# Weighted sums of a four-layer graph network: part of a product moved from GpSimd to VectorE, and wider steps in the first layer

**Profile.** How to read it: one execution, slowest core, us unless ns; L and a number is a source line. 1 busy time by engine, 2 the same in 40 slices (tenths; PEclk the granted TensorE clock), 3 DMA queues, 4 the chain that set the end, 5 groups by cost and what they waited for, 6 DMA issues and landing times. The chain is left out here.

```text
span 10955.0 us, 100838 instructions
## 1 busy us (share of the span) xinstructions
PE 4345.9 (40%) x23880; PEld 2592.7 (24%) x23880; DVE 6308.8 (58%) x15298; ACT 2813.3 (26%) x5842; POOL 7843.6 (72%) x7620
## 2 busy tenths in 40 slices
PE   2556773000233233310001899999991111111142
PEld 2445552000222222210001333333330111111121
DVE  7998883063455555527973899999981111111154
ACT  0001221041011010112760666666660000000043
POOL 3777777767677777775987777777757777777726
PEclk9999999999999999999999999999995555555575
DMA  6623443142222222232651222222211111111154
GB/s 244 194 28 88 110 111 61 22 142 72 64 66 63 68 66 63 66 142 85 237 209 34 35 41 41 39 40 39 39 33 25 36 37 34 37 37 37 33 188 139
DMA packets 797993, 862.30 MB, mean 79 GB/s; under 512 B 570324, under 2 KB 682717, under 8 KB 781051
## 3 DMA queue, kind: packets, MB, share of 16 engines
q1 hardware_dynamic: 532106, 481.66, 15.1%
q0 software_dynamic: 231360, 145.15, 7.7%
q10 hardware_dynamic: 34320, 233.60, 5.8%
HBM read 472.16 MB, written 399.63 MB: 80 GB/s over the span
## 5 line engine op out<-in xcount | busy, mean ns | idle before, releaser
L505 POOL DMA_INDIRECT net_g_st<-tab,net_g_ix x1568 | 1648.0, 1051 | 521.0 <-issue 497.5
L505 POOL DMA_INDIRECT sort_g_st<-table_rows,sort_g_ix x1568 | 1479.5, 944 | 636.6 <-issue 510.3
L1245 POOL DMA_INDIRECT perm<-pm_buf,pm_ix x1568 | 1520.6, 970 | 526.9 <-issue 496.3
L505 POOL DMA_INDIRECT z_g_st<-tabB,z_g_ix x1568 | 1481.6, 945 | 513.1 <-issue 499.2
L1485 DVE TENSOR_TENSOR net_pr<-net_pp,net_hk 128x1024 f32<-128x1024 f32 x1176 | 1412.7, 1214 | 179.7 <-PE net_pp L1591 109.5
L1882 DVE TENSOR_TENSOR_SCAN z_a<-keep_s,z_a 128x28 f32<-128x28 f32 x1760 | 317.9, 259 | 1602.7 <-DMA z_a<-fill_s 1602.6
L452 PE MATMUL pm_rk_look<-pm_rk_run_sb,pm_rk_oh_hi_t 98*128 98x128 f32 x1568 | 571.4, 488 | 1170.3 <-DVE pm_rk_before L409 1155.1
L1906 PE MATMUL z_pz<-ident,z_g_st 128*128 128x128 f32 x784 | 235.4, 399 | 1797.9 <-DMA z_g_st<-tabB,z_g_ix 1797.9
L1591 PE MATMUL net_pp<-net_fT,wall 32*128 32x512 f32 x4704 | 896.7, 643 | 32.1 <-DVE net_pr L1485 30.1
L1600 PE MATMUL net_py<-net_pr,sel 128*32 128x512 f32 x4704 | 765.5, 613 | 0.7 <-ACT net_o L1741 0.7
L452 PEld LDWEIGHTS pm_rk_look<-pm_rk_run_sb,pm_rk_oh_hi_t 98*128 98x128 f32 x1568 | 411.3, 323 | 1250.8 <-DVE pm_rk_before L409 1249.2
(11 more groups left out here) (452 smaller groups left out, 11934.4 us busy)
## 6 DMA issues: line engine op xcount, KB each, us to landing
rowsS<-ws_row SPq DMA_DIRECT2D x56, 1848.0 KB
fill_d<-sort_zero ACTq DMA_DIRECT2D x17, 3136.0 KB
sort_rk_krow<-key_rows ACTq DMA_DIRECT2D x56, 896.0 KB
pm_rk_krow<-key_rows ACTq DMA_DIRECT2D x56, 896.0 KB
unpack_in<-perm SPq DMA_DIRECT2D x8, 3724.0 KB
ws_in<-perm SPq DMA_DIRECT2D x56, 532.0 KB
fill_s<-sort_zero ACTq DMA_DIRECT2D x9, 3136.0 KB
pm_in<-fill_d SPq DMA_DIRECT2D x56, 504.0 KB
```

Of the source, the lines that this page charges most:

```text
L505: g.indirect_dma_start(S.st[k][:, j, :], None, S.table, bass.IndirectOffsetOnAxis(ap=S.ix[k][:, j:j + 1], axis=0)).then_inc(S.s_rows[k], 16)
L1245: g.indirect_dma_start(out, bass.IndirectOffsetOnAxis(ap=ix[k][:, j:j + 1], axis=0), buf[k][:, j, :], None).then_inc(s_put[k], 16)
```

**Timings so far.**

| what | value |
| --- | --- |
| time, median of 3 runs (lowest to highest) | 10984.23 us (10982.67 to 10997.06) |
| the profiled execution's own time / its span | 10956.76 us / 10955.0 us |
| GpSimd product for one head, 896 elements a partition, median, x280 | 2.54 us in ws1, 2.53 us in ws0 |
| GpSimd copy of the weights, median, x56 each | 0.28 us in ws1, 0.21 us in ws0 |
| VectorE scan of one head, 957 elements, median, x280 | 2.13 us |
| VectorE copy of the carry, shortest / median / longest of both phases, x112 | 0.20 / 1.38 / 2.60 us |
| ScalarE turn-back in ws0, one instruction of 924 elements | 1.87 us |
| idle time of GpSimd ended by the load of ws0, x54 | 102.2 us |
| DMA bytes in ws0 (2311 to 2525 us) and in ws1 (5093 to 5690 us) | 53.0 MB and 135.3 MB |

**Computes.**

```python
# layer 0
ex = jnp.exp(e - m[dst])
denom = jax.ops.segment_sum(ex, dst, num_segments=N)
alpha = ex / denom[dst]
out = jax.ops.segment_sum(h[src] * alpha[:, None], dst, num_segments=N)
...
# layer 1, four heads
e = jnp.exp(e - seg_max.T[:, src])
seg_sum = jax.ops.segment_sum(e.T, src, num_segments=n)
att = e / seg_sum.T[:, src]
msg = att[:, :, None] * hp[:, dst, :]
agg = jax.vmap(lambda m: jax.ops.segment_sum(m, src, num_segments=n))(msg)
out = agg.mean(axis=0) + bias
```

**Patch.** In ws1 GpSimd leaves out the upper 16 of the 32 features of the fourth head. ScalarE copies those features of the loaded rows, turned to feature order, into a PSUM tile, and VectorE multiplies them by the weights. In ws0 a stage has 56 columns (28 stages), and the one scan, now too long for the PSUM tile of `keep`, is made as two of 17 and 16 features. In both phases the carry is no longer a copy: it is an addition of the zero column of `keep`, which lies in PSUM. The input tiles are four, each with a semaphore of its own.

```diff
-    CH, WO, F1, NBUF = SG, W * (D + 1), D + 1, 4
+    CH, WO, F1, NBUF = SG if W == HEADS else 2 * SG, W * (D + 1), D + 1, 4
...
+    runs = [(w * F1, (w + 1) * F1) for w in range(W)] if W == HEADS else [(0, F1 // 2 + 1), (F1 // 2 + 1, F1)]
+    KF = runs[0][1]
...
-        inp = [ph.sb(f"in{k}", [P, CH, Win]) for k in range(2)]
+        inp = [ph.sb(f"in{j}", [P, CH, Win]) for j in range(NBUF)]
...
+        turned = [ph.ps(f"turned{k}", [P, D // 2, CH]) for k in range(2)] if W == HEADS else None
...
                         for h in range(W):
-                            g.tensor_tensor(acc[j][:, h * D:(h + 1) * D, 1:], inp[k][:, :, 0:D].rearrange("p c d -> p d c"),
-                                            ex[:, h, bass.ds(t * CH, CH)].unsqueeze(1).to_broadcast([P, D, CH]), ALU.mult).then_inc(s_terms, 1)
+                            d = D if h < HEADS - 1 else D // 2
+                            g.tensor_tensor(acc[j][:, h * D:h * D + d, 1:], inp[j][:, :, 0:d].rearrange("p c d -> p d c"),
+                                            ex[:, h, bass.ds(t * CH, CH)].unsqueeze(1).to_broadcast([P, d, CH]), ALU.mult).then_inc(s_terms, 1)
...
-                        v.wait_ge(s_terms, per * t + 3 * per)
-                        st.did(v.tensor_copy(acc[j][:, :, 0], acc[j - 1][:, :, CH]))
+                        if W == HEADS:
+
+                            v.wait_ge(s_tu, t + NBUF + 1)
+                            v.wait_ge(s_row[k], i * 2 + j // 2 + 1)
+                            st.did(v.tensor_tensor(acc[j][:, W * D - D // 2:W * D, 1:], turned[k][:],
+                                                   ex[:, W - 1, bass.ds(t * CH, CH)].unsqueeze(1).to_broadcast([P, D // 2, CH]), ALU.mult))
+                        v.wait_ge(s_terms, per * t + (NBUF + 1) * per)
                         v.wait_ge(s_keep, t + 1)
+                        st.did(v.tensor_tensor(acc[j][:, :, 0], acc[j - 1][:, :, CH], keep[k][:, 0, 0:1].to_broadcast([P, WO]), ALU.add))
                         st.settle()
...
+                        for f0, f1 in runs:
+                            x = acc[j][:, f0:f1, :].rearrange("p f c -> p (f c)")
+                            st.did(v.tensor_tensor_scan(x, keep[k][:, 0:f1 - f0, :].rearrange("p f c -> p (f c)"), x, 0.0, ALU.mult, ALU.add))
...
+                def turn_rows(i, j):
+
+                    k, t = j % 2, i * NBUF + j
+                    act.wait_ge(s_in[j], 16 * i + 16)
+                    act.nop(nofuse=True)
+                    act.wait_ge(s_acc, t + 2)
+                    act.nop(nofuse=True)
+                    act.copy(turned[k][:], inp[j][:, :, D // 2:D].rearrange("p c d -> p d c")).then_inc(s_tu, 1)
```

More of the change, by code:

```diff
@@ L1051, in weighted_sums @@
 def weighted_sums(nc, K, name, O, rows, Win, ex, W, out):
-    CH, WO, F1, NBUF = SG, W * (D + 1), D + 1, 4
+    CH, WO, F1, NBUF = SG if W == HEADS else 2 * SG, W * (D + 1), D + 1, 4
     per = W + 1
-    quads = STAGES // NBUF
+    stages = EC // CH
+    quads = stages // NBUF
+    runs = [(w * F1, (w + 1) * F1) for w in range(W)] if W == HEADS else [(0, F1 // 2 + 1), (F1 // 2 + 1, F1)]
+    KF = runs[0][1]
     with phase(nc, name) as ph:
-        inp = [ph.sb(f"in{k}", [P, CH, Win]) for k in range(2)]
+        inp = [ph.sb(f"in{j}", [P, CH, Win]) for j in range(NBUF)]
         acc = [ph.sb(f"acc{k}", [P, WO, CH + 1]) for k in range(NBUF)]
         row = [ph.sb(f"row{k}", [P, CH, WO]) for k in range(2)]
-        keep = [ph.ps(f"keep{k}", [P, F1, CH + 1]) for k in range(2)]
-        s_in, s_row, s_out = ([ph.sem(f"{x}{k}") for k in range(2)] for x in ("in", "row", "out"))
+        keep = [ph.ps(f"keep{k}", [P, KF, CH + 1]) for k in range(2)]
+        turned = [ph.ps(f"turned{k}", [P, D // 2, CH]) for k in range(2)] if W == HEADS else None
+        s_tu = ph.sem("tu")
+        s_row, s_out = ([ph.sem(f"{x}{k}") for k in range(2)] for x in ("row", "out"))
+        s_in = [ph.sem(f"in{j}") for j in range(NBUF)]
         s_terms, s_keep, s_acc, s_own, s_z = (ph.sem(x) for x in ("terms", "keep", "acc", "own", "z"))
@@ L1068, in load @@
                 def load(i, j):
-                    k, t = j % 2, i * NBUF + j
+                    t = i * NBUF + j
                     sp.wait_ge(s_terms, per * t + per)
-                    sp.dma_start(inp[k][:].rearrange("p c w -> p (c w)"),
-                                 rows.rearrange("(p c) -> p c", p=P)[:, bass.ds(t * (CH * Win), CH * Win)]).then_inc(s_in[k], 16)
+                    sp.nop(nofuse=True)
+                    if W == HEADS:
+                        sp.wait_ge(s_tu, t + 1)
+                        sp.nop(nofuse=True)
+                    sp.dma_start(inp[j][:].rearrange("p c w -> p (c w)"),
+                                 rows.rearrange("(p c) -> p c", p=P)[:, bass.ds(t * (CH * Win), CH * Win)]).then_inc(s_in[j], 16)
                 def store(i, j):
@@ L1092, in _ @@
                 for k in range(2):
-                    sp.wait_ge(s_out[k], 16 * (STAGES // 2) + 16)
+                    sp.wait_ge(s_out[k], 16 * (stages // 2) + 16)
             @block.gpsimd
             def _(g):
-                g.sem_inc(s_terms, 2 * per)
+                g.sem_inc(s_terms, NBUF * per)
                 with g.Fori(0, quads) as i:
@@ L1101, in _ @@
                         n = i * 2 + j // 2
-                        g.wait_ge(s_in[k], 16 * n + 16)
+                        g.wait_ge(s_in[j], 16 * i + 16)
                         g.wait_ge(s_row[k], n + 1)
@@ L1119, in _ @@
                 with v.Fori(0, quads) as i:
-                    st.loop(i, NBUF * (W + 1))
+                    st.loop(i, NBUF * (len(runs) + (2 if W == HEADS else 1)))
                     for j in range(NBUF):
                         k, t = j % 2, i * NBUF + j
-                        v.wait_ge(s_terms, per * t + 3 * per)
-                        st.did(v.tensor_copy(acc[j][:, :, 0], acc[j - 1][:, :, CH]))
+                        if W == HEADS:
+                            v.wait_ge(s_tu, t + NBUF + 1)
[3 more added lines that the diff above has]
+                        v.wait_ge(s_terms, per * t + (NBUF + 1) * per)
                         v.wait_ge(s_keep, t + 1)
+                        st.did(v.tensor_tensor(acc[j][:, :, 0], acc[j - 1][:, :, CH], keep[k][:, 0, 0:1].to_broadcast([P, WO]), ALU.add))
                         st.settle()
-                        for w in range(W):
-                            x = acc[j][:, w * F1:(w + 1) * F1, :].rearrange("p f c -> p (f c)")
-                            st.did(v.tensor_tensor_scan(x, keep[k][:].rearrange("p f c -> p (f c)"), x, 0.0, ALU.mult, ALU.add))
+                        for f0, f1 in runs:
+                            x = acc[j][:, f0:f1, :].rearrange("p f c -> p (f c)")
+                            st.did(v.tensor_tensor_scan(x, keep[k][:, 0:f1 - f0, :].rearrange("p f c -> p (f c)"), x, 0.0, ALU.mult, ALU.add))
                         st.settle()
@@ L1139, in wide_keep @@
                     act.wait_ge(s_acc, t + 2)
-                    act.copy(keep[k][:, :, 1:], O.keep[:, bass.ds(t * CH, CH)].unsqueeze(1).to_broadcast([P, F1, CH])).then_inc(s_keep, 1)
+                    act.copy(keep[k][:, :, 1:], O.keep[:, bass.ds(t * CH, CH)].unsqueeze(1).to_broadcast([P, KF, CH])).then_inc(s_keep, 1)
+                def turn_rows(i, j):
[5 more added lines that the diff above has]
+                    act.copy(turned[k][:], inp[j][:, :, D // 2:D].rearrange("p c d -> p d c")).then_inc(s_tu, 1)
                 def turn_back(i, j):
@@ L1147, in turn_back @@
                     act.copy(row[k][:], acc[j][:, :, 1:].rearrange("p f c -> p c f")).then_inc(s_row[k], 1)
+                act.sem_inc(s_tu, NBUF)
                 for k in range(2):
@@ L1152, in _ @@
                 wide_keep(0, 0)
+                if W == HEADS:
+                    turn_rows(0, 0)
                 with act.Fori(0, quads - 1) as i:
@@ L1155, in _ @@
                         wide_keep(i * NBUF + j + 1, (j + 1) % 2)
+                        if W == HEADS:
+                            turn_rows(*((i, j + 1) if j + 1 < NBUF else (i + 1, 0)))
                         turn_back(i, j)
@@ L1159, in _ @@
                         wide_keep((quads - 1) * NBUF + j + 1, (j + 1) % 2)
+                        if W == HEADS:
+                            turn_rows(quads - 1, j + 1)
                     turn_back(quads - 1, j)
```

**Estimate beforehand.** VectorE was to bound ws1 at about 9.45 us a stage (45 us saved) and DMA to bound ws0 at 5.8 us (some 32 us saved). Together 77 us off gave 10907 us, range 10875 to 10945 us.

**Effect.** Run time went down by 0.84%.

| what | before | after |
| --- | --- | --- |
| median of 4 runs | 10989.01 us | 10901.31 us (10878.05 to 10908.95) |
| ratio, 95% interval | | 0.9916 [0.9904, 0.9928] |
| profiled execution's time / span | 10956.76 / 10955.0 us | 10878.05 / 10876.3 us |
| ws0, its first load to the first load of the next phase | 2310.4 to 2526.5 = 216.1 us | 2310.6 to 2468.6 = 158.0 us |
| ws1, the same | 5093.0 to 5694.4 = 601.4 us | 5037.1 to 5610.1 = 573.0 us |

The kernel is faster by 0.84%, or 92 us of 10989, by the ratio of the runs' means; the medians of the table lie 88 us apart. In the traces ws0 gives 58.1 us and ws1 28.4 us, 86.5 us together. The rest of the program, untouched, is 7.8 us longer in the profiled execution of after, less than the 31 us by which its own runs differ; so the two phases are the whole of the gain.

The account below looks back on a forecast made before the run.

Parts of the forecast that it names:

- the mechanism of ws1: ws1: with half a product off GpSimd and a PSUM operand in the carry, VectorE sets a stage of about 9.45 us.
- ws1 was to give 45 us: ws1: the stage falls from about 10.25 to about 9.45 us, 0.8 us times 56, or 45 us.
- ws0 was to give 32 us: ws0: 162 us plus about 18 us to fill and drain, against 212 us, a saving of some 32 us.
- the carry's copy, 1.72 us beside GpSimd and 0.29 us without it, waits for GpSimd: ws1, VectorE: 1.4 us of the copy's 1.72 us is waiting for GpSimd, which the PSUM operand was expected to end.
- VectorE would set the stage of ws1: ws1: VectorE needs 9.4 us, GpSimd about 9.2, ScalarE 8.8 and gaps; the stage is about 9.45 us.
- The carry and its gap: ws1, VectorE: the carry was put at some 0.3 us a stage.
- the wait for the last scan and the releases: ws1, VectorE: gaps were put at 0.3 us a stage.
- ScalarE would keep up: ws1: ScalarE needs 6.95 + 0.97 us and 0.9 us for the turned rows, 8.8 us and gaps a stage.
- the DMA engines would hold ws0 at 5.8 us a stage: ws0: compute's 5.3 us a stage asks for 350 GB/s, about the full DMA rate; 5.8 us was taken, 162 us in all.
- the 5.3 us forecast for it: ws0: GpSimd's need for a stage of 56 columns, beside 4.8 us of VectorE and 4.7 us of ScalarE.
- The 18 us for filling and draining: ws0: about 18 us to fill and drain, added to the 162 us of stages.
- the two savings add up in the end of the program: Whole kernel: both phases lie end to end with the rest, so their savings add up to 77 us.

**Why the prediction was right on the time and wrong in its shares.**

The kernel went from 10989 to 10901 us, a ratio of 0.9916 [0.9904, 0.9928]. The prediction said 10907 us, between 10875 and 10945 us. The direction held, and so did the mechanism of ws1 (the phase with four heads); in ws0 (the phase with one head) the stage was set by another part than the one forecast. Both sizes were off, in opposite directions: ws1 was to give 45 us and gave 28, and ws0 was to give 32 us and gave 58. That the total came within 6 us of the forecast is luck to that extent, as errors of 17 and 26 us with opposite signs cancelled in part.

The main cause of the gain is in ws0, two thirds of it: there GpSimd had waited for rows that could only be asked for once it had left one of two input tiles, and four tiles in steps of 56 columns took that wait away: between the stages it was 51.5 us before, and none after. With two tiles put back ws0 took 199.3 us in place of 158.0, with steps of 28 columns put back 178.4 us, with both put back 216.4 us, as before the change. So the tiles are worth 38 to 41 us and the width 17 to 20 us, whichever is taken first. At 28 columns this needs the carry that doesn't wait for GpSimd: with four tiles, ws0 took 285.6 us with the carry as a copy and 178.4 us with the carry as an addition of a zero in PSUM. At 56 columns it needs it little (166.0 against 158.0 us), as VectorE's 4.1 us of scans then end shortly before GpSimd's product of 4.9 us does.

The main cause in ws1 is the move of half a product off GpSimd, which had no idle time: with the product put back on GpSimd, ws1 took 598.2 us in place of 573.0. The move pays only with the cheap carry: with the copy put back ws1 took 653.1 us, and the whole kernel 10988 us, as much as before the change.

Point by point:

- That the carry's copy, 1.72 us beside GpSimd and 0.29 us without it, waits for GpSimd, and that an operand in PSUM ends this: right. The addition took 0.38 us with the zero in PSUM and 2.06 us with the zero in SBUF, beside the same GpSimd products. So it is the place of the operand that counts, not the operation. The Trainium skill's "SBUF — State Buffer" (section "Who interferes with whom") says that a VectorE instruction with two SBUF inputs contends with a GpSimd instruction that reads SBUF. The trace agrees for the addition, whose second input was one broadcast column (2.06 us). The same section of the Trainium skill says that in the modes that use both ports whoever issues first holds the shared pair for its whole instruction. The Trainium skill's "VectorE: DVE Perf Modes" (section "Mode 2×_2P") says that an fp32 copy from SBUF to SBUF can use both read ports for its one tensor. The trace agrees in the copy's wait, 1.96 us for the carry beside a GpSimd product; no run here shows the mode itself.
- That VectorE would set the stage of ws1: right, with its size off. The prediction had 9.45 us, the trace 9.77. Scans (8.28 us) and product (0.54 us from its start to the carry's) were as forecast. The carry and its gap took 0.42 us for 0.3, the wait for the last scan and the releases 0.42 for 0.3, and the loop over four stages costs another 0.42 us a turn, 0.1 us a stage. These three terms of a tenth, times 56, are the 17 us that were missing. Before the change the gap was longer once a turn as well, 0.63 us in place of 0.23, but the copy behind it then waited less for GpSimd (1.32 us in place of 1.70), so that GpSimd's stage of 10.25 us hid it.
- That ScalarE would keep up: right. Its turned rows took 0.95 us for a forecast 0.9, and it is busy for 457 of 515 us.
- That the DMA engines would hold ws0 at 5.8 us a stage: wrong, and the step that failed. The prediction divided the rate by the busy share, 258 GB/s by 0.90, and took 350 GB/s as the most there was for larger pieces; at 350 GB/s a stage takes 5.4 us, and the 5.8 us that it took instead had no reason given. It did not price the two further input tiles, which turned out to be the larger part of ws0. With pieces of 28 columns as before, but four tiles, the DMA engines moved 316 GB/s at 93%, after the change 370 GB/s at 97%. GpSimd set the stage instead, at 5.01 us, even a little below the 5.3 us forecast for it: its product of 1792 elements took 4.87 us, less than two of 2.53. 28 stages of 0.8 us less are 22 of the 26 us that ws0 gave beyond the forecast; the other 4 come from the phase before the change, which took 216.1 us and not 212. The 18 us for filling and draining were as forecast.
- That the two savings add up in the end of the program: right, 58.1 and 28.4 us against 92 us in the timed runs, whose interval reaches from 79 to 105 us.

**What to carry to other kernels.**

Two engines that block each other need to be looked at as a pair. Here a short instruction that waits for the other engine cost nothing while something else set the stage, and cost its full wait once work was moved onto its own engine, or buffers were added. Without the operand in PSUM the moved half product made ws1 longer (653.1 us in place of 601.4), and so did the added tiles ws0 at 28 columns (285.6 in place of 216.1); only the tiles together with the wider steps paid without it (166.0 us). The operand by itself paid next to nothing (216.4 us in ws0). Before dividing a transfer rate by a busy share to find its ceiling, ask whether a load could have been issued earlier: the share was 0.89 in a stretch that was bound by two tiles and the time to landing.

**What the runs showed of the hardware that was not expected.**

- More input tiles made a phase slower by a third, from 216.1 to 285.6 us, at the same work and the same copy: with the rows always there, GpSimd and VectorE were freed by the same scan, and GpSimd was first each time. Before, with rows coming late, the copy took 1.2 us in the mean from 2330 to 2450 us, in place of 2.4 with four tiles, and a stage took 3.7 us in place of 5.0.
- The DMA engines' rate at a nearly full share is not one number. In ws0 from 2330 to 2450 us they moved 256 GB/s at 0.89 (28 columns, two tiles), 316 at 0.93 (28, four), 283 at 0.91 (56, two) and 370 at 0.97 (56, four). Per full share that is 288, 340, 311 and 381 GB/s: it rose with the size of the pieces and with the number of input tiles.
